# One exponential and one maximum over two PSUM banks, instead of one for each head

## What was changed

`exp(b, k)` and `exp(b, k + 1)` become `exp_pair(b, k)`, `head_max(b, k)` and `head_max(b, k + 1)` become `pair_max(b, k)`, in the main loop and, for the exponentials, in the last sequence. The two score banks become one tensor of two banks, and the two max banks another. An operation waits for both heads and raises its semaphore by 2. The sixteen maxima of sequence 0 stay single, and the program of TensorE is unchanged.

```diff
-        score_bank = [bank(f"score_bank{i}") for i in range(2)]
-        max_bank = [bank(f"max_bank{i}") for i in range(2)]
+        score_pair, max_pair = (ctx.enter_context(nc.psum_tensor(n, [P, 2, 512], F32))
+                                for n in ("score_bank", "max_bank"))
+        score_bank, max_bank = ([pair[:, i] for i in range(2)] for pair in (score_pair, max_pair))
...
-            def exp(b, k):
+            def exp_pair(b, k):
                 n = HEADS * b + k
                 if k % LANES == 0 and n >= RING:
                     act.wait_ge(pv_done, n // LANES - RING // LANES + 1)
-                act.wait_ge(scores_ready, n + 1)
-                act.activation(probs[:, k % RING].rearrange("p t s -> p (t s)"), score_bank[k % 2][:, :], ACT.Exp,
-                               scale=SCALE).then_inc(probs_ready, 1)
+                act.wait_ge(scores_ready, n + 2)
+                act.activation(probs[:, k % RING:k % RING + 2].rearrange("p h t s -> p (h t s)"),
+                               score_pair[:, :, :].rearrange("p h c -> p (h c)"), ACT.Exp, scale=SCALE)\
+                    .then_inc(probs_ready, 2)
...
+            def pair_max(b, k):
+                dve.wait_ge(max_scores_ready, HEADS * b + k + 2)
+                dve.tensor_reduce(neg_max[:, b % 2, :, k:k + 2].rearrange("p t h -> p h t"),
+                                  max_pair[:, :, :].rearrange("p h (t s) -> p h t s", t=TT), AX.X, ALU.max,
+                                  negate=True).then_inc(max_done, 2)
...
-                head_max(b + 1, 0)
-                head_max(b + 1, 1)
+                pair_max(b + 1, 0)
                 if b >= 3:
                     hide(b - 3, 2, ffn_bank)
-                head_max(b + 1, 2)
-                head_max(b + 1, 3)
+                pair_max(b + 1, 2)
```

More of the change, by code:

```diff
@@ L715, in _ @@
             for b in range(LAST):
-                exp(b, 0)
-                exp(b, 1)
+                exp_pair(b, 0)
                 if b >= 2:
@@ L720, in _ @@
                 copy_max_t(b, 1, prep_bank)
-                exp(b, 2)
-                exp(b, 3)
+                exp_pair(b, 2)
                 if b >= 1:
@@ L726, in _ @@
                     place_v(2, prep_bank)
-                exp(b, 4)
-                exp(b, 5)
+                exp_pair(b, 4)
                 if 1 <= b < B - 3:
@@ L732, in _ @@
                     gate_tanh(b - 2, 0, ffn_bank)
-                exp(b, 6)
-                exp(b, 7)
+                exp_pair(b, 6)
                 if 1 <= b < B - 3:
@@ L738, in _ @@
                     copy_attn_t(b - 1)
-                exp(b, 8)
-                exp(b, 9)
+                exp_pair(b, 8)
                 copy_max_t(b + 1, 0, prep_bank)
-                exp(b, 10)
-                exp(b, 11)
+                exp_pair(b, 10)
                 if b >= 2:
                     gate_tanh(b - 2, 1, ffn_bank)
-                exp(b, 12)
-                exp(b, 13)
+                exp_pair(b, 12)
                 if b + 3 < B:
                     place_v(b + 3, prep_bank)
-                exp(b, 14)
-                exp(b, 15)
+                exp_pair(b, 14)
                 if b >= 2:
@@ L760, in _ @@
             copy_pv(b - 1)
-            for k in range(2, 6):
-                exp(b, k)
+            for k in range(2, 6, 2):
+                exp_pair(b, k)
             copy_attn_t(b - 1)
             gate_tanh(b - 2, 0, max_bank[0])
-            exp(b, 6)
-            exp(b, 7)
+            exp_pair(b, 6)
             gate_tanh(b - 2, 1, max_bank[1])
-            exp(b, 8)
-            exp(b, 9)
+            exp_pair(b, 8)
             gate_tanh(b - 2, 2, ffn_bank)
-            exp(b, 10)
-            exp(b, 11)
+            exp_pair(b, 10)
             copy_xn2_t(b - 1)
-            for k in range(12, 16):
-                exp(b, k)
+            for k in range(12, 16, 2):
+                exp_pair(b, k)
             gate_tanh(b - 1, 0, max_bank[0])
@@ L932, in _ @@
             for b in range(LAST):
-                head_max(b + 1, 0)
-                head_max(b + 1, 1)
+                pair_max(b + 1, 0)
                 if b >= 3:
                     hide(b - 3, 2, ffn_bank)
-                head_max(b + 1, 2)
-                head_max(b + 1, 3)
+                pair_max(b + 1, 2)
                 if b >= 3:
                     output(b - 3, ffn_bank)
-                head_max(b + 1, 4)
-                head_max(b + 1, 5)
+                pair_max(b + 1, 4)
                 if b >= 1:
@@ L945, in _ @@
                     normalise(b - 1)
-                head_max(b + 1, 6)
-                head_max(b + 1, 7)
+                pair_max(b + 1, 6)
                 if b >= 2:
@@ L954, in _ @@
                         eps_of_x(c)
-                head_max(b + 1, 8)
-                head_max(b + 1, 9)
+                pair_max(b + 1, 8)
                 if b >= 1:
@@ L959, in _ @@
                     stats_of_x1(b - 1)
-                head_max(b + 1, 10)
-                head_max(b + 1, 11)
+                pair_max(b + 1, 10)
                 if b >= 1:
@@ L964, in _ @@
                     eps_of_x1(b - 1)
-                head_max(b + 1, 12)
-                head_max(b + 1, 13)
+                pair_max(b + 1, 12)
                 if b >= 2:
                     hide(b - 2, 1, ffn_bank)
-                head_max(b + 1, 14)
-                head_max(b + 1, 15)
+                pair_max(b + 1, 14)
             b = LAST
```

## What the kernel has to compute

```python
Q, K, V = heads(layernorm(x) @ w_q.T), heads(ctx @ w_k.T), heads(ctx @ w_v.T)   # 16 heads of 8
scores = einsum('bhtd,bhsd->bhts', Q, K) / sqrt(8)
attn = softmax(where(mask, scores, -inf))
x = x + einsum('bhts,bhsd->bhtd', attn, V).reshape(b, t, d) @ w_o.T
h = silu(layernorm(x) @ wg.T) * (layernorm(x) @ wu.T)
out = x + h @ wd.T
```

## Where the time went without the edit

| | |
|---|---|
| time, median of 2 runs | 185.08 us (183.2 to 186.95) |
| the profiled execution's time | 183.38 us |
| its span in the profile | 181.6 us |
| granted TensorE clock, mean | 0.991 |
| busy: PE / PEld / DVE / ACT / POOL | 91% / 57% / 74% / 60% / 35% |
| chain that ended last | PE 53%, DVE 19%, DMA 10%, issue 9%, ACT 3%, SPq 3% |
| of it, by line | L340 13%, L790 (maximum) 10%, L280 10% |
| exponentials, L599 | 128 of 598 ns, 70.2 us |

### Its profile

How to read it: one execution, slowest core, us unless ns; L and a number is a source line. 1 busy time by engine, 2 the same in 40 slices (tenths; PEclk the granted TensorE clock), 3 DMA queues, 4 the chain that set the end, 5 groups by cost and what they waited for, 6 DMA issues and landing times.

```text
span 181.6 us, 4286 instructions
## 1 busy us (share of the span) xinstructions
PE 164.7 (91%) x1630; PEld 103.2 (57%) x1630; DVE 133.8 (74%) x311; ACT 109.4 (60%) x230; POOL 63.2 (35%) x108
## 2 busy tenths in 40 slices
PE   5776999998998799999999999999999999999484
PEld 4466655554654446567655765565465557646473
DVE  6844679788599779868896889789789962714743
ACT  4434421885586588757866787677578656764130
POOL 8520655450408642970495067000500230100100
PEclk9996999999999999999999999999999999999999
DMA  4719979288069015904930683099000000000001
GB/s 141 282 55 204 243 136 223 75 204 152 2 168 177 11 38 155 163 5 123 205 60 0 175 162 49 4 227 152 5 2 29 5 0 8 28 0 0 4 31 58
DMA packets 17525, 17.06 MB, mean 94 GB/s; under 512 B 1536, under 2 KB 16128, under 8 KB 16832
## 3 DMA queue, kind: packets, MB, share of 16 engines
q1 hardware_dynamic: 17040, 16.12, 38.6%
q10 hardware_dynamic: 464, 0.67, 1.4%
HBM read 9.24 MB, written 7.34 MB: 91 GB/s over the span
## 4 chain that ended last, share of the span: by engine, by line
PE 53%; DVE 19%; DMA 10%; issue 9%; ACT 3%; SPq 3%; POOLq 0%; POOL 0%
PE pv_bank L340 13%; DVE neg_max L790 10%; PE score_bank L280 10%; DMA wff_int<-w_ff 4%; PE ffn_bank L393 4%; PE ffn_bank L381 3%; DMA k_rows<-kq_parts 3%; DMA ctx_all<-ctxT 2%; PE ffn_bank L384 2%; PE max_bank L297 2%; PE prep_bank L319 2%; PE post_bank L356 2%; PE post_bank L369 2%; DVE stats L859 2%; DVE x L853 2%
## 5 line engine op out<-in xcount | busy, mean ns | idle before, releaser
L790 DVE TENSOR_REDUCE neg_max<-max_bank 128x2 f32<-128x512 f32 x128 | 82.0, 684 | 15.6 <-PE max_bank L297 15.2
L599 ACT ACTIVATE probs<-score_bank 128x512 f32<-128x512 f32 x128 | 70.2, 598 | 22.2 <-PE score_bank L280 22.2
L297 PE MATMUL max_bank<-k_ops,q_ops 49*128 49x256 bf16 x256 | 43.2, 273 | 3.7 <-DVE neg_max L790 3.7
L280 PE MATMUL score_bank<-q_ops,k_ops 51*128 51x256 bf16 x256 | 42.7, 273 | 0.7 <-ACT probs L599 0.4
L340 PE MATMUL pv_bank<-probs,v_ops 128*32 128x256 f32 x512 | 34.7, 385 | 0.0
L280 PEld LDWEIGHTS score_bank<-q_ops,k_ops 51*128 51x128 bf16 x256 | 19.3, 94 | 20.0 <-ACT probs L599 9.7
L297 PEld LDWEIGHTS max_bank<-k_ops,q_ops 49*128 49x128 bf16 x256 | 16.7, 94 | 10.3 <-DVE neg_max L790 7.0
L1046 POOL CAST max_parts<-neg_max 128x16 bf16<-128x16 f32 x14 | 2.7, 196 | 54.0 <-DVE neg_max L790 54.0
L340 PEld LDWEIGHTS pv_bank<-probs,v_ops 128*32 128x32 f32 x512 | 14.6, 109 | 10.4 <-issue 4.2
L1053 POOL TENSOR_TENSOR rstd<-var,minus_half 128x2 f32<-128x2 f32 x8 | 5.6, 701 | 32.7 <-DVE var L872 32.7
L416 PE MATMUL pv_bank<-ident_bf 128*128 128x128 bf16 x150 | 14.6, 251 | 1.9 <-POOL ident_bf L1076 1.9
(11 more groups left out here) (123 smaller groups left out, 226.6 us busy)
## 6 DMA issues: line engine op xcount, KB each, us to landing
k_ops<-k_rows SPq DMA_DIRECT2D x7, 384.0 KB, 4.7
q_ops<-q_rows SPq DMA_DIRECT2D x7, 384.0 KB, 6.3
k_rows<-kq_parts SPq DMA_DIRECT2D x8, 192.0 KB, 2.1
q_rows<-kq_parts SPq DMA_DIRECT2D x8, 192.0 KB, 2.2
k_rows<-kq_parts SPq DMA_DIRECT2D x8, 128.0 KB, 2.1
q_rows<-kq_parts SPq DMA_DIRECT2D x8, 128.0 KB, 2.1
out<-y SPq DMA_DIRECT2D x7, 128.0 KB, 2.3
x_all<-x SPq DMA_DIRECT2D x1, 768.0 KB, 6.3
```

The lines of the kernel that those rows point to most:

```text
L280: mm = pe.matmul(score_bank[k % 2][:, t * S:(t + 1) * S], rows(k_ops, b, ROWS)[:, k, t * P:(t + 1) * P], rows(q_ops, b, ROWS)[:, k, :], st ...
L297: mm = pe.matmul(max_bank[k % 2][:, t * S:(t + 1) * S], rows(q_ops, b, MAX_ROWS)[:, k, t * P:(t + 1) * P], rows(k_ops, b, MAX_ROWS)[:, k, ...
L599: act.activation(probs[:, k % RING].rearrange("p t s -> p (t s)"), score_bank[k % 2][:, :], ACT.Exp, scale=SCALE).then_inc(probs_ready, 1)
L790: dve.tensor_reduce(neg_max[:, b % 2, :, k], max_bank[k % 2][:, :].rearrange("p (t s) -> p t s", t=TT), AX.X, ALU.max, negate=True).then_i ...
```

## Expected

TensorE was taken to bound the kernel's middle, the loss sitting in short slots: 2.8 + 2.8 = 5.6 us, plus perhaps 1 us of delays, less about 1.5 us given back, net about 5 on 185.1: 189.8 us, range 184.5 to 194.5.

## Timing with the edit

The kernel now needs 6.5% more time.

| | before | changed |
|---|---|---|
| median, us (runs) | 186.16 (10) | 196.07 (11) |
| lowest to highest, us | 182.52 to 186.95 | 193.57 to 197.46 |
| the profiled execution, us | 183.38 | 196.07 |
| its span, us | 181.6 | 194.3 |
| its mean granted clock | 0.991 | 0.965 |

Slower: the ratio is 1.0652, 95% interval 1.0581 to 1.0724. The runs of both kernels spread with TensorE's granted clock, and the ratio leaves disturbed runs out, so it is larger than the ratio of the two medians (1.053).

What follows compares the result with a forecast made beforehand.

Steps and rivals of the forecast that it cites:

- The length of a slot in turns: In short slots, the distance between pairs: 1.20 plus 0.65 plus a release, about 1.95 us, 0.4 us longer than 1.54 us.
- The way to the other side: TensorE's other matmuls cover nearly all gaps, and 0.07 us saved per pair comes through: 184 us; no chance of its own.
- The give-back: Shorter operations over two banks (1.20 us where a pair takes 1.27 us) return about 1.5 us in all.
- The short slots: Writing and reducing in turns lengthens slots where TensorE has little else to do: 2.8 + 2.8 = 5.6 us.
- four stretches of four maxima in a row: In the first two batches, where four maxima run in 2.48 us, turns add about 0.7 us each, 2.8 us.
- seven slots: About seven short slots of 1.54 us, one in each later batch, each 0.4 us longer, 2.8 us.
- 1 us of consequences: Exponentials and maxima ending some 0.2 us later delay a few things TensorE waits for: perhaps 1 us.

## Afterwards

### Why the prediction was right in its direction and short in its size

The prediction was that a pair of banks is written and reduced in turns, that short slots (a slot is the stretch in which the scores of two heads are made) therefore grow to about 1.95 us, and that this costs about 5 us net. The direction and the mechanism held; the sum was less than half of what the profiled executions show (12.7 us) and half of the difference between the medians (9.9 us).

**The main cause** is that both banks of a pair are handed over together. With narrow operations of the old width that merely wait for both heads and release both banks at once the kernel took 195.72 us, against 196.07 us for the change and 185.56 us for the kernel before beside it. The maximum does most of it: only the maxima in pairs 194.81 us, only the exponentials in pairs 190.14 us. The Trainium skill says, on its page "Perfetto Trace Analysis" (Optimizing Tensor Performance, Matmuls), that independent matmuls should rotate through PSUM banks, so that emptying one overlaps with filling the next. The runs agree: giving that up made the kernel slower by 9.9 us between the medians.

**The length of a slot in turns** was right. Forecast were 1.95 us; the trace has 1.98 to 2.00 us, in sequence 0 1.23 us of maximum and 0.77 us from its end to the start of the next. The way to the other side that was considered, that TensorE's other matmuls cover the gaps, holds for the slots that were already 2 us and longer: of the 0.54 us that sequence 3 grew, 0.44 us are its one slot of 1.54 us.

**The give-back was wrong.** The step was that the shorter operations, 0.07 us a pair, would return about 1.5 us in all. The operations are shorter (1,224 ns against 1.27 to 1.29 us), but narrow operations in turns have the same slot of 1.99 us and nearly the same time, 195.72 against 196.07 us. At a mean clock of 0.974 they took 195.11 to 195.90 us, the wide ones 195.04 to 195.28 us (three runs each): at most some 0.4 us comes back. On "Advanced Engine Details and Errata" (The Read-Write Bubble) the Trainium skill advises tiles of 512 or 1,024 elements to spread the fixed latency of an instruction. Here that is worth some 0.06 us for each pair in the operation's own record, and no gain in the kernel's time that stands clear of the spread.

**The short slots were undercounted.** The step was four stretches of four maxima in a row at 0.7 us, seven slots at 0.4 us and 1 us of consequences, 6.6 us. Counted from the first maximum of each sequence to that of the next, in profiled executions (us); the last column is the changed kernel with 106 extra matmuls of no use in TensorE's pauses in sequences 0 and 1:

| sequence | before | changed | changed, pauses filled, full clock |
|---|---|---|---|
| 0 | 15.02 | 18.15 | 17.74 |
| 1 | 15.66 | 19.21 | 17.79 |
| 2 | 16.57 | 17.42 | 17.42 |
| 3 | 17.19 | 17.73 | 17.73 |
| 4 | 17.19 | 17.72 | 17.74 |
| 5 | 16.68 | 17.73 | 17.73 |
| 6, to its last slot | 14.02 | 14.85 | 14.85 |
| from there to the end | 35.63 | 37.75 | 36.08 |
| sum | 147.96 | 160.56 | 157.08 |

At full clock the turns cost 157.08 - 147.96 = 9.1 us: 4.8 us in the first two sequences, 3.8 us in the next five, and 0.5 us after them. The slots of about 1.54 us, one in each of sequences 1 to 6, grew by 0.44 to 0.46 us each, 2.7 us for the six, where 2.8 us had been put down for seven. Missed were three things. The four stretches cost 3.7 us instead of 2.8, as the one in sequence 0 at 41.05 us has two short slots in it and grew by 1.3 us; a fifth stretch, in sequence 2, added 0.4 us. The slots of 1.5 to 1.6 us at the borders of sequence 1 were not counted. This is the kernel before on VectorE at these places.

```profile
41.05 2.48 DVE L790 TENSOR_REDUCE neg_max<-max_bank 128x2 f32<-128x512 f32 x4
43.72 1.29 DVE L790 TENSOR_REDUCE neg_max<-max_bank 128x2 f32<-128x512 f32 x2 [0.20 <-PE max_bank L297]
...
48.66 1.29 DVE L790 TENSOR_REDUCE neg_max<-max_bank 128x2 f32<-128x512 f32 x2 [0.81 <-PE max_bank L297]
50.27 2.48 DVE L790 TENSOR_REDUCE neg_max<-max_bank 128x2 f32<-128x512 f32 x4 [0.33 <-PE max_bank L297]
...
62.77 1.29 DVE L790 TENSOR_REDUCE neg_max<-max_bank 128x2 f32<-128x512 f32 x2 [0.94 <-PE max_bank L297]
64.32 1.29 DVE L790 TENSOR_REDUCE neg_max<-max_bank 128x2 f32<-128x512 f32 x2 [0.25 <-PE max_bank L297]
```

The border slots are 1.61 and 1.55 us long and became 1.99 and 2.07 us, 0.9 us together. The rest, 1.4 us against the 1 us of consequences, is mostly slots of sequences 5 and 6 that grew by 0.1 to 0.2 us beside their one short slot, and the 0.5 us at the end.

**The clock was not in the sum at all.** In the changed execution TensorE's clock fell from 2.4 to 1.2 GHz at 41.9 and 65.8 us, behind the pauses that the turns leave, and a third time near 184.5 us. The execution's 160.56 us against 157.08 us at full clock puts this at 3.5 us. That is read from one execution of each, and it is not the clock's share of the difference between the medians: other runs of the kernel before had mean clocks down to 0.972, where its profiled one had 0.991. At 0.972 to 0.974 the change cost about 9 us (185.84 to 186.43 us before, 194.66 to 195.28 us changed), which leaves an estimated 1 us of the 9.9 us to the clock. That the falls in sequences 0 and 1 follow from the pauses is likely and not shown: all three traces of kernels with the maxima in turns and the pauses unfilled have them and the kernel before does not, but the execution with the pauses filled also lacks falls at places where nothing was filled. The third fall was not filled by any run, came and went, and is left open.

### What to carry to other kernels

Two banks that are emptied by one operation are one buffer: before merging two operations, write down the turn (fill, operation, release) and hold it against the length of every slot, not of the typical one. A wide operation saves only its fixed cost, here 0.06 us of 1.29 us, and did not pay for the lost overlap of 0.4 to 0.8 us a short slot. When an engine waits in order for two others, the wait list names the one in front; run each alone to see which one holds.

### What the runs showed of the hardware

In the changed kernel TensorE's granted clock fell to 0.50 twice without any long idle time: ahead of the fall at 65.8 us it had been busy 2.02 of 3.80 us, with pauses of at most 1.1 us; ahead of the one at 41.9 us even 2.28 of 2.90 us. In the kernel before it was busy, by the records there are, only 1.37 of 3 us between 57 and 60 us, and the granted clock stayed at 1.00. So the busy share of such a stretch alone does not tell where the clock fell.

A maximum over 1,024 columns in two banks takes 1,224 ns and one over 512 takes 684 to 691 ns, so about 540 ns for the second 512 columns; two narrow ones back to back take 1.29 us, so their records overlap by some 0.08 us.
